# Attention on one core: the second pass's scores and exponentials by single head in three banks, four banks for the maxima, and the units of both passes interleaved

**Trace summary.** How to read it: one execution, slowest core, us unless ns; L and a number is a source line. 1 busy time by engine, 2 the same in 40 slices (tenths; PEclk the granted TensorE clock), 3 DMA queues, 4 the chain that set the end, 5 groups by cost and what they waited for, 6 DMA issues and landing times. The chain is left out here.

```text
span 1329.7 us, 24204 instructions
## 1 busy us (share of the span) xinstructions
PE 1078.5 (81%) x6982; PEld 726.6 (55%) x6982; DVE 896.3 (67%) x2805; ACT 633.1 (48%) x1314; POOL 601.6 (45%) x759
## 2 busy tenths in 40 slices
PE   2968988892868638999999999999987688898860
PEld 1957877882757502333333333333286688787750
DVE  5786444343968549998899898999176894344436
ACT  1202554452756413666767666767762204454530
POOL 1923777774868610222222222222306606777750
PEclk9999999995989956999999999999986558999985
DMA  6601333323455421111211111200003402223339
GB/s 219 203 25 42 95 98 99 98 79 100 128 155 169 155 77 43 48 56 52 63 56 62 56 57 51 63 37 2 2 1 116 143 1 85 87 95 96 97 115 317
DMA packets 85997, 117.77 MB, mean 89 GB/s; under 512 B 13278, under 2 KB 66284, under 8 KB 82800
## 3 DMA queue, kind: packets, MB, share of 16 engines
q1 hardware_dynamic: 69120, 79.50, 19.0%
q0 software_dynamic: 13632, 33.59, 8.0%
q10 hardware_dynamic: 3120, 3.15, 0.7%
HBM read 75.48 MB, written 43.78 MB: 90 GB/s over the span
## 5 line engine op out<-in xcount | busy, mean ns | idle before, releaser
L1265 ACT ACTIVATE a_probs<-a_ps_s 128x1024 f32<-128x1024 f32 (+3 forms) x384 | 294.4, 813 | 172.8 <-PE a_ps_s L1297 171.6
L1180 POOL TENSOR_SCALAR_AFFINE_SELECT a_probs<-a_probs 128x256 f32<-128x256 f32 x256 | 102.5, 406 | 369.4 <-ACT a_probs L1265 366.6
L1198 DVE CUSTOM_DVE_ANT_0 a_unused<-a_ps_m,const_sb 128x128 bf16<-128x128 f32 (+3 forms) x512 | 234.2, 485 | 27.1 <-PE a_ps_m L1282 17.3
L1282 PE MATMUL a_ps_m<-st_k,st_q 98*128 98x512 bf16 (+3 forms) x768 | 219.4, 344 | 32.3 <-PEq L154 24.6
L352 POOL DMA_INDIRECT v_sb<-xn_dram,f_token_i x142 | 145.6, 1025 | 125.5 <-DVE f_token_i L451 79.5
L1200 DVE TENSOR_REDUCE a_max_a<-a_ps_m 128x1 f32<-128x512 f32 x256 | 175.7, 686 | 13.9 <-PE a_ps_m L1282 13.7
L1297 PE MATMUL a_ps_s<-st_q,st_k 98*128 98x512 bf16 (+3 forms) x768 | 180.5, 329 | 1.5 <-ACT a_probs L1265 1.4
L1282 PEld LDWEIGHTS a_ps_m<-st_k,st_q 98*128 98x128 bf16 x768 | 68.0, 98 | 204.5 <-DVE a_max_a L1200 54.8
L474 DVE TENSOR_TENSOR f_h<-f_ps_gu,f_sg 128x176 f32<-128x176 f32 x142 | 48.5, 341 | 185.1 <-ACT f_sg L535 185.1
L357 POOL DMA_INDIRECT y_dram<-v_sb,f_pair_i x142 | 143.8, 1013 | 46.3 <-issue 39.8
L1310 PE MATMUL a_ps_ctx<-a_probs,a_v_st 128*32 128x512 f32 (+3 forms) x1536 | 163.6, 498 | 1.3 <-POOL a_probs L1180 0.6
(11 more groups left out here) (173 smaller groups left out, 2237.9 us busy)
## 6 DMA issues: line engine op xcount, KB each, us to landing
xn_dram<-v_sb SPq DMA_DIRECT2D x64, 128.0 KB, 3.4
p_yb<-y_dram SPq DMA_DIRECT2D x32, 256.0 KB, 2.9
v_sb<-y_dram SPq DMA_DIRECT2D x32, 256.0 KB, 3.9
st_q<-qk_dram SPq DMA_DIRECT2D x16, 384.0 KB
st_k<-qk_dram SPq DMA_DIRECT2D x16, 384.0 KB
qk_dram<-p_rT_hi SPq DMA_DIRECT2D x16, 256.0 KB, 3.3
qk_dram<-p_rT_mid SPq DMA_DIRECT2D x16, 256.0 KB, 4.2
qk_dram<-p_rT_lo SPq DMA_DIRECT2D x16, 256.0 KB, 9.3
```

Of the source, the lines that this page charges most:

```text
L1180: pool.affine_select(out=tri, in_=tri, compare_op=ALU.is_ge, fill=zero, base=0, pattern=[[0, 2], [1, P]], channel_multiplier=-1).then_inc( ...
L1198: dve.tensor_tensor_reduce(unused[:, bank, 0:nk], ps, cst("mask")[:, HALF - nk:HALF], 1.0, NEG, ALU.add, ALU.max, at).then_inc(taken, 1)
L1265: act.activation(probs[:, s % 4, :, 0:nq], ps_s[s % 2][:, :, 0:nq], ACT.Exp, scale=float(HD) ** -0.5).then_inc(exp_done, 1)
L1282: pe.matmul(ps_m[bank][:, 0:nk], q_st[b][:, h, P * i:P * i + P], k_st[b][:, h, k0:k0 + nk], start=True, stop=True).then_inc(passed, 1)
```

**Old kernel.**

- median of 3 runs: 1333.2 us (1329.59 to 1333.78)
- the profiled execution: its own time, its span: 1331.4 us, 1329.7 us
- busy in the span: PE, DVE, ACT, POOL: 1078.5, 896.3, 633.1, 601.6 us
- L1265, the exponentials: busy, count, mean: 294.4 us, 384, 813 ns
- L1282, first-pass matmuls: busy, count: 219.4 us, 768
- L1297, second-pass matmuls: busy, count: 180.5 us, 768
- L1310, matmuls with v: busy, count: 163.6 us, 1536
- L1198 and L1200, maxima: busy: 234.2 us, 175.7 us

**Reference program.**

```python
def attn(h):                                  # h = layernorm(x), 4 x 1024 x 256, 16 heads of 16
    q, k, v = proj(Wq), proj(Wk), proj(Wv)
    q, k = rope(q), rope(k)
    scores = einsum('bhqd,bhkd->bhqk', q, k) / sqrt(16)
    probs = softmax(scores + causal)
    return einsum('bhqk,bhkd->bhqd', probs, v) @ Wo.T

x = x + 0.5 * ffn(layernorm(x))
x = x + attn(layernorm(x))
x = x + 0.5 * ffn(layernorm(x))
```

**Modification.** A unit of the second pass becomes one head: one matmul into one bank of three (ps_s), and one exponential over that bank. Its matmul waits for the exponential three units before. The banks freed go to ps_m, which has four; a first-pass unit then waits for the maximum four units before. The order on TensorE within a step becomes: first head's scores, one first-pass unit, second head's scores, a second first-pass unit, the product with v if there is one, the rest. The list STEPS is made with other weights: a step counts its columns plus 40, a first-pass unit its keys plus 90, and the products with v no longer count. What is left out below replaces 3 by BANKS_M in the numbering of banks and counts two units per step in two semaphore values.

```diff
@@ -695,12 +695,12 @@
 def first_pass_schedule():
 
 
-    times = [nq + (V_SHARE * UNITS2[s - LAG][3] if s % 2 and s >= LAG else 0) for s, (_, _, _, nq, _) in enumerate(UNITS2)]
-    done, total, all_keys = sum(times[:MAX_STEP]), sum(times), sum(n for _, _, _, n in UNITS1)
+    times = [nq + PER_STEP for _, _, _, nq, _ in UNITS2]
+    done, total, all_keys = sum(times[:MAX_STEP]), sum(times), sum(n + PER_UNIT for _, _, _, n in UNITS1)
     at = all_keys * (1 - done / total)
     r, keys, ahead, steps = 0, 0, 1, []
     while keys < at:
-        keys += UNITS1[r][3]
+        keys += UNITS1[r][3] + PER_UNIT
         r += 1
     early = r
     for time in times:
@@ -720,7 +720,8 @@
 
 
 SPLIT = 2
-V_SHARE = 1.0
+PER_STEP, PER_UNIT = 40, 90
+BANKS_M, BANKS_S = 4, 3
 MAX_STEP = 16
 STEPS, EARLY = first_pass_schedule()
 assert sum(len(u) for u in STEPS) == N1
@@ -732,7 +733,7 @@
 PASSED[12].append(("sums", 0, 0))
 PASSED[MAX_STEP + 2].append(("maxima", 1, 0))
 PER_GROUP = sum(len(x) for x in PASSED)
-assert PER_GROUP % 3 == 0 and MAX_STEP + 4 < N2
+assert MAX_STEP + 4 < N2
 
 
 class Stacks:
@@ -1084,14 +1085,14 @@
         q_st, k_st = stacks.q, stacks.k
         v_st = [sb(f"v_st{i}", [P, TB, HG, 2 * HD]) for i in range(2)]
         probs = sb("probs", [P, 4, 2, HALF])
-        unused = sb("unused", [P, 3, HALF], BF16)
+        unused = sb("unused", [P, BANKS_M, HALF], BF16)
         max_a = sb("max_a", [P, 2, HG, TB])
         max_b = sb("max_b", [P, 2, HG, TB // 2])
         max_row = sb("max_row", [HG * TB, 2, P], BF16)
         ctxT = sb("ctxT", [P, 2, HALF])
         recip = sb("recip", [P, 2, 4, HG])
-        ps_s = [pb(f"ps_s{i}", [P, 2, HALF]) for i in range(2)]
-        ps_m = [pb(f"ps_m{i}", [P, HALF]) for i in range(3)]
+        ps_s = [pb(f"ps_s{i}", [P, HALF]) for i in range(BANKS_S)]
+        ps_m = [pb(f"ps_m{i}", [P, HALF]) for i in range(BANKS_M)]
         ps_ctx = pb("ps_ctx", [P, HALF])
         padded = sem("padded")
         max_in = [sem(f"max_in{i}") for i in range(RING)]
@@ -1175,7 +1176,7 @@
 
             def group(g, b):
                 for c, n in enumerate(CUTS):
-                    pool.wait_ge(exp_done, N2 * g + n + 1)
+                    pool.wait_ge(exp_done, 2 * (N2 * g + n + 1))
                     tri = probs[:, n % 4, :, 0:P]
                     pool.affine_select(out=tri, in_=tri, compare_op=ALU.is_ge, fill=zero, base=0, pattern=[[0, 2], [1, P]],
                                        channel_multiplier=-1).then_inc(cut_done, 1)
@@ -1190,8 +1191,8 @@
 
                 h, i, k0, nk = UNITS1[r]
                 dve.wait_ge(passed, n + 1)
-                if not known(n, 0, 1, 2):
-                    dve.wait_ge(taken, n - 2)
+                if n >= BANKS_M:
+                    dve.wait_ge(taken, n - BANKS_M + 1)
                 ps = ps_m[bank][:, 0:nk]
                 at = max_a[:, b % 2, h, i:i + 1] if k0 == 0 else max_b[:, b % 2, h, i - 4:i - 3]
                 if k0 + nk == P * (i + 1):
@@ -1259,10 +1260,12 @@
                         evacuate(g - 1, 1, passed_before(g))
                     if s == 10:
                         evacuate(g, 0, passed_before(g))
-                    act.wait_ge(scored, N2 * g + s + 1)
                     if not (is_first(g) and s < 4):
                         act.wait_ge(pv_done, NV * g + s // 2 - 1)
-                    act.activation(probs[:, s % 4, :, 0:nq], ps_s[s % 2][:, :, 0:nq], ACT.Exp, scale=float(HD) ** -0.5).then_inc(exp_done, 1)
+                    for n in range(2):
+                        unit = 2 * (N2 * g + s) + n
+                        act.wait_ge(scored, unit + 1)
+                        act.activation(probs[:, s % 4, n, 0:nq], ps_s[unit % BANKS_S][:, 0:nq], ACT.Exp, scale=float(HD) ** -0.5).then_inc(exp_done, 1)
 
             groups(act, group)
             evacuate(NGR - 1, 1, TOTAL)
@@ -1272,8 +1275,8 @@
             ident = cst("ident")
 
             def free(n):
-                if not known(n, 0, 1, 2):
-                    pe.wait_ge(taken, n - 2)
+                if n >= BANKS_M:
+                    pe.wait_ge(taken, n - BANKS_M + 1)
 
             def first_unit(b, r, n, bank):
 
@@ -1287,21 +1290,20 @@
                 pe.wait_ge(max_ready, g + 1)
                 pe.transpose(ps_m[bank][0:HG * TB, 0:P], max_a[:, b % 2, :, :].rearrange("p h i -> p (h i)"), ident).then_inc(passed, 1)
 
-            def second_unit(g, b, s):
+            def second_unit(g, b, s, n):
 
                 half, j, q0, nq, pair = UNITS2[s]
-                if not (is_first(g) and s < 2):
-                    pe.wait_ge(exp_done, N2 * g + s - 1)
-                for n in range(2):
-                    h = 2 * pair + n
-                    mm = pe.matmul(ps_s[s % 2][:, n, 0:nq], k_st[b][:, h, P * j:P * j + P], q_st[b][:, h, q0:q0 + nq],
-                                   start=True, stop=True)
-                mm.then_inc(scored, 1)
+                unit = 2 * (N2 * g + s) + n
+                if unit >= BANKS_S:
+                    pe.wait_ge(exp_done, unit - BANKS_S + 1)
+                h = 2 * pair + n
+                pe.matmul(ps_s[unit % BANKS_S][:, 0:nq], k_st[b][:, h, P * j:P * j + P], q_st[b][:, h, q0:q0 + nq],
+                          start=True, stop=True).then_inc(scored, 1)
 
             def times_v(g, b, v):
 
                 half, j, q0, nq, _ = UNITS2[2 * v]
-                pe.wait_ge(exp_done, N2 * g + 2 * v + 2)
+                pe.wait_ge(exp_done, 2 * (N2 * g + 2 * v + 2))
                 if 2 * v in CUTS:
                     pe.wait_ge(cut_done, len(CUTS) * g + CUTS.index(2 * v) + 2)
                 if j == 0:
@@ -1348,11 +1350,13 @@
                     if s == 0:
 
                         pe.wait_ge(max_in[b], turns(g, b) * 32)
-                    second_unit(g, b, s)
+                    second_unit(g, b, s, 0)
+                    pass_on(step[:1])
+                    second_unit(g, b, s, 1)
                     if s == 1 and not is_first(g):
                         times_v(g - 1, (b - 1) % RING, NV - 1)
 
-                    pass_on(step[:SPLIT])
+                    pass_on(step[1:SPLIT])
                     if s % 2 == 1 and s >= LAG:
                         if s == LAG:
                             pe.wait_ge(v_copied, g + 1)
```

More of the change, by code:

```diff
@@ L1142, in passed_in @@
                     if exists(g + ahead):
-                        steps[-1].append((kind, ahead, r, number + k, (bank + k) % 3))
+                        steps[-1].append((kind, ahead, r, number + k, (bank + k) % BANKS_M))
                         k += 1
@@ L1157, in group @@
                 if not (isinstance(g, int) and g > NGR - RING):
-                    wait(sp, scored, N2 * g)
+                    wait(sp, scored, 2 * N2 * g)
                     stacks.load(sp, g + RING - 1, (b + RING - 1) % RING)
@@ L1230, in _ @@
             for r in range(N1):
-                read_unit(0, r, r, r % 3)
-            rows_of_max(0, N1, N1 % 3)
+                read_unit(0, r, r, r % BANKS_M)
+            rows_of_max(0, N1, N1 % BANKS_M)
             for r in range(EARLY):
-                read_unit(1, r, N1 + 1 + r, (N1 + 1 + r) % 3)
+                read_unit(1, r, N1 + 1 + r, (N1 + 1 + r) % BANKS_M)
             def group(g, b):
@@ L1246, in _ @@
             groups(dve, group)
-            divide(NGR - 1, 1, TOTAL, TOTAL % 3)
+            divide(NGR - 1, 1, TOTAL, TOTAL % BANKS_M)
         @block.scalar
@@ L1324, in _ @@
             for r in range(N1):
-                first_unit(0, r, r, r % 3)
-            turn_max(0, 0, N1, N1 % 3)
+                first_unit(0, r, r, r % BANKS_M)
+            turn_max(0, 0, N1, N1 % BANKS_M)
             for b in range(1, RING):
@@ L1331, in _ @@
             for r in range(EARLY):
-                first_unit(1, r, N1 + 1 + r, (N1 + 1 + r) % 3)
+                first_unit(1, r, N1 + 1 + r, (N1 + 1 + r) % BANKS_M)
             def group(g, b):
@@ L1370, in _ @@
             times_v(NGR - 1, (NGR - 1) % RING, NV - 1)
-            turn_ctx(NGR - 1, 1, TOTAL, TOTAL % 3)
+            turn_ctx(NGR - 1, 1, TOTAL, TOTAL % BANKS_M)
 def output_phase(nc, cst, x_sb, variance, mean, v_sb, wo_hi, wo_lo, out):
```

**Outcome.** Run time stayed within half a per cent, up by 0.38%.

The changed kernel took 1336.26 us (median of 11 runs, 1334.64 to 1341.36) against 1332.7 us for the kernel before (11 runs): a ratio of the means of 1.0038, with a 95% interval of 1.0025 to 1.0052. It is slower by 5.1 us by the means, 3.6 us by the medians, where 1322 us was forecast.

What follows compares the result with a forecast made beforehand. The prediction took TensorE and VectorE to hold each other up through three small banks in the interleaved stage. It summed -12 (stage) - 2 (group 0's first pass) + 3 (last group) = -11 us, to 1322 us, range 1307 to 1339.

Steps and rivals of the forecast that it cites:

- the pool: Interleaved stage: some 37 us of VectorE's time lost to coupling with TensorE, a third of it, about 12 us, expected back.
- The stall of 0.23 us: Interleaved stage: two first-pass matmuls take 0.66 us against 0.43 us for scores, the second waiting for a maximum.
- the way to the other side: Fourth score waits for an exponential three units old; groups grow 0.8 us, end 4 us, time 1349 us; slower: chance 0.27.
- let VectorE run ahead: Interleaved stage: fourth bank and first-pass units spread between heads let VectorE work ahead over the product with v; about 12 us back.
- ScalarE's added time: Second-pass exponentials split by head: about 165 ns for each of 24 steps, 4 us per group, ScalarE still below the others.
- The end: Last group, no first pass beside it: ScalarE sets the pace, 3 us charged.
- The part ahead of the loop: Group 0's first pass, which VectorE bounds ahead of the loop: some 2 us gained.

**Why the prediction was wrong.**

**The main cause.** The change takes one of four score banks away, and with three a score matmul of the second pass waits for the exponential three units back. TensorE now loses 1.25 us per group ahead of the scores, and 1.20 us of it lie ahead of scores that start within 0.075 us of that exponential's end. The round trip is 1.14 us from the start of a 512-column score to the next score in the same bank, of which three scores cover 0.65 us and first-pass matmuls among them the rest, where there are enough. The stalls rose from 0.30 to 1.25 us per group, 12.4 us over thirteen groups, and the last group, which has nothing to put between, went from 23.4 to 26.8 us. Against that stand 9.8 us given back in the thirteen groups by the fourth bank for the maxima; from its start to its end the attention went from 482.8 to 489.9 us. That it is the bank's round trip, runs showed from both sides: with four single score banks (and three for the maxima) the stalls ahead of scores were 0.12 us per group and the last group 23.6 us; with the exponentials cut to a quarter of their columns, three banks kept, they were 0.47 us, the last group 23.0 us, and the whole took 1321.97 us, 0.9947 of the kernel before (1329.29 us beside it).

**VectorE's idle time taken for the gain to be had.** The prediction took 37 us of VectorE's idle time in the interleaved stage as the pool and expected a third of it, 12 us, back. The size came out near, 9.8 us, but by luck, since the pool was wrong: of 28.42 us per group TensorE's matmuls fill 25.90 us undisturbed and another 1.21 us is 0.1 us ahead of each product with v, which no run changed. Only 1.3 us per group were real stalls, some 17 us over thirteen groups, for both kinds together, and 9.8 us of them came back. The stall of 0.23 us from which the prediction reasoned was read too large as well: its second first-pass matmul began 0.12 us late, for its bank, and the other 0.10 us are the delay ahead of the product with v. VectorE idled in the kernel before mostly because TensorE, busy with its other matmuls, had not produced the next unit; 24.7 us of VectorE's idle time from 560 to 900 us ended with a first-pass matmul, while first-pass stalls of TensorE make 11 us there (0.92 us in each of 12 groups).

```profile
DVE a_unused L1198 <- PE a_ps_m L1282: 13.9, 49, 0.6
DVE a_max_a L1200 <- PE a_ps_m L1282: 10.8, 24, 0.6
```

**The stall named as the way to the other side was left out of the sum.** The prediction named it, TensorE stalling on ScalarE at three single banks, and priced it at 0.8 us per group with nothing gained; measured were 0.95 us per group beside the gain. That it would not be nothing could be seen ahead: two scores took 0.43 us from start to start, so three fill 0.65 us, and a 512-column exponential alone lasts 595 ns, with the start of the exponential and of the next score still to add. Yet the sum put the stall at nothing in the groups, and held only 3 us for the last one. This is the step that turned the sign: a term of 12.4 us was missing from the sum.

**Spreading first-pass units between heads does not let VectorE run ahead.** That was half of the mechanism expected. With the old banks and pairs, the new list and order alone made the kernel slower, 1.0118, since TensorE stalls 2.03 us per group ahead of first-pass units instead of 0.92. With the new banks and the old list and order, those stalls were 0.16 us, as small as in the changed kernel: the fourth bank removes them by itself. What list and order do is cover the scores' round trip: with the old ones on the new banks the scores' stalls were 3.90 us per group and the ratio 1.0330. So the three parts hang together: the order costs on the old banks, and the banks cost 1.0330 without the order; together they come to 1.0038.

**ScalarE's added time was oversized, and was not the cost.** Forecast were 165 ns per step, 4 us per group; ScalarE's busy time rose from 19.1 to 20.7 us per group, 1.6 us, or 67 ns per step. Mean durations were added, but exponentials in a row overlap: four of 512 columns lie within 2.06 us, so with 0.6 us for the last one they start every (2.06 - 0.6) / 3 = 0.49 us, 0.11 us less than one lasts. The Trainium skill states such an overlap, about 93 ns, in "ScalarE: Activation LUTs", section "What ACT_TABLE_LOAD costs"; the trace agrees roughly, with 110 ns. And ScalarE's time was not on the path: single heads in four banks and pairs in two double banks, with the same list and order, gave 1.0112 and 1.0118.

**The end was near in size, for another reason.** 3 us were charged to the last group because ScalarE would set the pace; it lost 3.4 us, through the three score banks. With four single banks and the same number of exponentials it took 23.6 us. Group 14, whose first-pass units thin out, lost 1.8 us in the same way (its stalls ahead of scores went from 0.7 to 2.9 us) and was not thought of. The part ahead of the loop gave 1.4 us where 2 were forecast.

**What to carry to other kernels.**

When banks are moved from one ring (banks used in turn) to another, price both rings: the round trip of a bank (start of the producer to the next start in the same bank) against what the producer has to do meanwhile; where the work in between is less than the round trip, the difference is lost each time. The gain to be had on a pipelined engine is read from start to start of its instructions and not from the idle time of the engine it waits for. An order of work is tuned to its banks: judge order and banks together, since each alone can be slower.

**What the runs showed of the hardware beyond that.**

The first matmul of each product with v (f32, behind bf16 matmuls) began about 0.1 us later than the undisturbed interval of the matmul ahead of it gives, in all eight kernels that were traced, 1.2 us per group, whatever the banks, the order or the length of the exponentials. What causes it was not tried.

The granted clock fell to half for 3.4 us in the last group of the kernels with the new banks and the old order: once with the old list, twice with the new one, and that group took 28.8 and 30.1 us, where the changed kernel, at the full clock throughout it, took 26.8 us. In the six other traces the last group ran at the full clock.
